# A new order of calls on every engine of a two-layer gated linear attention kernel, with 24 dummy matmuls and the residual load on another queue

## The chip, the cores and the metric

The kernel runs on the eight cores of one Trainium2 chip. Every core runs the same program on its own slice of the data; no core waits for another. The time is the device time of the slowest core in microseconds (us). A core has these engines: TensorE (PE in the profile; its weight loads are PEld), VectorE (DVE), ScalarE (ACT), GpSimd (POOL) and SyncE (SP). Each takes its own instructions strictly in order, and they wait for one another by semaphores. SP, ACT and POOL also issue DMA transfers on queues of their own.

## What is computed

The input x is 4 x 32 channels x 128 lines x 64 positions. Two layers follow each other, the first along the positions, the second along the lines. Each layer is

```python
def _gla(x, Wq, Wk, Wv, Wg1, Wg2, Wr, gn, Wo):       # x: unfolded tokens, D = 64
    q, k, v = x @ Wq * Dk ** (-0.5), x @ Wk, x @ Wv
    gk = log_sigmoid(x @ Wg1 @ Wg2) / 32.0
    gc = cumsum(gk, axis=2)                          # inside chunks of 32 tokens
    q_i, k_i = q * exp(gc), k * exp(-gc)
    A = where(mask, einsum('ncthd,ncshd->nchts', q_i, k_i), 0.0)
    ...                                              # plus a state carried from chunk to chunk
    o = o / sqrt(mean(o * o, -1, keepdims=True) + EPS) * gn
    r = x @ Wr
    return (o * (r * sigmoid(r))) @ Wo

u = _ln4d(x, gamma, beta)                            # LayerNorm over the 32 channels
g = _gla(_unfold(u), ...)                            # unfold: two neighbouring tokens, 64 numbers
y = _deconv1d(g, ct_w, ct_b) + x                     # and the same again on y, along the other axis
```

## The kernel before

**Tiles.** A core has one batch entry and half of the positions. A layer is cut into eight groups of 512 own tokens. Groups 0 to 7 are layer 0; each has two halves of 512 tokens of context (halves 0 to 15). Groups 8 to 15 are layer 1, with one half each (halves 16 to 23). Scores of a whole sequence are computed at once, and the decay is split off as q times exp(c) and k times exp(-c).

**Normalization.** LayerNorm runs in chunks, 0 to 3 for layer 0 and 4 to 7 for layer 1: mean_x (TensorE, a product with ones32), center (VectorE), square_x (ScalarE), var_x (TensorE), log_x and exp_x (ScalarE), norm_x (VectorE), split_hi (ScalarE), split_lo (VectorE). copy_hi and copy_lo write the first tokens straight into a token tile F; all other token tiles are filled by load_group (SP, L276 to L298), four DMAs each.

**One half kh.** project_z (L805, L806) gives the gate's logits. gate_exp (ScalarE L402), cap_gate (VectorE L593), gate_log (ScalarE L414), max_gate and split_gate_hi (VectorE) and split_gate_lo (GpSimd L345; VectorE for halves 0 and 16) turn them into two fp16 parts, which sum_gate adds up (TensorE, into pC). decay_exp_q and decay_exp_k (ScalarE L425, L431) and decay_q and decay_k (VectorE) make the decayed queries QI and keys ki out of project_q and project_k (L821, L822). project_v and copy_v (ScalarE L408) make the values. In layer 0 the queries are then spread to block-diagonal form by spread_q (SP L300 to L308), four DMAs per half, QI to Qbd; scores0 (L866) waits for them. Layer 1 has no spreading (scores1).

**One group g.** mask_scores (VectorE L643, L649), attend0 or attend1 (TensorE L900), square_o (ScalarE), mean_square (TensorE L923), log_ms (ScalarE); project_r (TensorE), exp_r, copy_r, sigmoid_log (ScalarE), cap_exp_r (VectorE L657), out_r and factor_log (VectorE), factor (ScalarE), gated_out (GpSimd L353). head0 or head1 (TensorE) is the output projection with the deconvolution, for one of nine pieces of groups; store (VectorE) adds the bias and the residual. store(0) to store(3) (L695) end layer 0 and read the residual XRES, which SP loads with a single DMA of 512 KB (L326); store(4) to store(8) (L704) end layer 1, and store_rows (SP) writes the output.

**Order.** Every engine has a list of calls written out by hand: SP from L316, GpSimd from L356, ScalarE from L484, VectorE from L718, TensorE from L964. A call waits on the semaphores that its data need, and everything that stands behind it on its engine waits with it. The lists interleave the steps of several halves and groups.

**Clock.** The profile lists the clock that the chip grants TensorE, in shares of the full 2.4 GHz; it is seen at full and at half speed. A helper for dummy matmuls exists (L766) but is called nowhere in this kernel:

```python
def keep_clock(count, bank):
    for _ in range(count):
        nc.tensor.matmul(bank[:, 0:P], ones32[:], ones32[:], start=True, stop=True)
```

The matmul is 128 x 128 by 128 columns in fp32, waits for nothing, signals nothing, and writes into a PSUM bank whose content is not needed then. A dummy must therefore stand behind the last reader of that bank; where the order does not say so, a wait is put ahead of it.

Of the kernel before, what the change touches and what calls it, by code (L numbers as in the profile page):

```python
# [55 lines left out]
DMA = 16  # L56
# [45 lines left out]
def build(nc, x, xres, const, layers, out):  # L102
    ctx = ExitStack()
    with ctx:  # L104
# [164 lines left out]
        def _(sp):  # L269
# [58 lines left out]
            load_group(10); load_group(11); load_group(12); load_group(13); load_group(14); load_group(15); store_rows(4)  # L328
            store_rows(5); store_rows(6); store_rows(7); store_rows(8)
# [3 lines left out]
        def _(pool):  # L333
# [26 lines left out]
            split_gate_lo(19); split_gate_lo(20); gated_out(8); split_gate_lo(21); gated_out(9); split_gate_lo(22)  # L360
            split_gate_lo(23); gated_out(10); gated_out(11); gated_out(12); gated_out(13); gated_out(14)

        @block.scalar
        def _(act):
# [120 lines left out]
            square_x(0); square_x(1); log_x(0); exp_x(0); log_x(1); exp_x(1); split_hi(0); copy_hi(0); split_hi(1)  # L485
            gate_exp(0); square_x(2); gate_log(0); copy_hi(1); log_x(2); gate_exp(1); gate_log(1); copy_v(0); exp_x(2)
            decay_exp_q(0); decay_exp_k(0); gate_exp(2); copy_v(1); gate_log(2); square_x(3); decay_exp_q(1); decay_exp_k(1)
            gate_exp(3); copy_v(2); gate_log(3); decay_exp_q(2); decay_exp_k(2); log_x(3); gate_exp(4); exp_x(3); gate_log(4)
            exp_r(0); copy_r(0); copy_v(3); split_hi(2); decay_exp_q(3); decay_exp_k(3); gate_exp(5); copy_v(4)
            sigmoid_log(0); gate_log(5); decay_exp_q(4); split_hi(3); decay_exp_k(4); gate_exp(6); copy_v(5); gate_log(6)  # L490
            square_o(0); exp_r(1); copy_r(1); copy_v(6); gate_exp(7); decay_exp_q(5); decay_exp_k(5); gate_log(7); copy_v(7)
            log_ms(0); gate_exp(8); decay_exp_q(6); decay_exp_k(6); gate_log(8); sigmoid_log(1); exp_r(2); copy_r(2)
            gate_exp(9); square_o(1); gate_log(9); copy_v(8); decay_exp_q(7); decay_exp_k(7); factor(0); gate_exp(10)
            decay_exp_q(8); decay_exp_k(8); gate_log(10); copy_v(9); exp_r(3); copy_r(3); log_ms(1); gate_exp(11)
            decay_exp_q(9); sigmoid_log(2); gate_log(11); decay_exp_k(9); square_o(2); gate_exp(12); decay_exp_q(10)
            decay_exp_k(10); copy_v(10); factor(1); sigmoid_log(3); copy_v(11); gate_log(12); exp_r(4); copy_r(4); copy_v(12)
            log_ms(2); gate_exp(13); decay_exp_q(11); decay_exp_k(11); square_o(3); factor(2); gate_log(13); decay_exp_q(12)
            decay_exp_k(12); log_ms(3); gate_exp(14); exp_r(5); copy_r(5); square_o(4); factor(3); gate_log(14); copy_v(13)
            sigmoid_log(4); log_ms(4); gate_exp(15); decay_exp_q(13); decay_exp_k(13); gate_log(15); square_o(5); factor(4)
            decay_exp_q(14); decay_exp_k(14); sigmoid_log(5); exp_r(6); copy_r(6); copy_v(14); decay_exp_q(15); sigmoid_log(6)  # L500
            square_x(4); decay_exp_k(15); log_ms(5); square_o(6); exp_r(7); copy_r(7); factor(5); sigmoid_log(7); log_x(4)
            copy_v(15); exp_x(4); log_ms(6); square_o(7); factor(6); last_sigmoid(7); log_ms(7); factor(7); split_hi(4)
            square_x(5); log_x(5); square_x(6); exp_x(5); log_x(6); exp_x(6); split_hi(5); split_hi(6); copy_hi(2)
            square_x(7); gate_exp(16); gate_log(16); copy_v(16); gate_exp(17); gate_log(17); decay_exp_q(16); decay_exp_k(16)
# [249 lines left out]
        def _(pe):  # L754
# [341 lines left out]
```

## Time and profile before

| | |
|---|---|
| time, median of 3 runs | 185.85 us (185.18 to 186.27) |
| time of the profiled execution | 186.25 us |
| its span on the slowest core (core 0) | 184.5 us |
| spans of the eight cores | 184.5, 183.7, 181.6, 183.4, 183.7, 182.8, 183.3, 182.5 us |
| mean granted clock of the eight cores | 0.95 to 0.974 |

The span goes from the first to the last instruction on a core; the time adds what lies around it, 1.8 us here. The profile is that of core 0. TensorE is busy for 86% of the span, VectorE for 82%, ScalarE for 73%, GpSimd for 27%; SP and the other queues only issue transfers. Milestones on core 0, by the start of the call on TensorE: project_z(0) at 14.9 us, project_z(3) at 25.8, head0(0) at 82.3, head0(3) at 104.3, project_z(16) (layer 1 begins) at 110.3, project_z(18) at 117.5, scores1(15, 1) at 171.3, end at 184.5.

### The profile page before, as it was taken

To read this page: it belongs to the slowest core of one execution; us is meant where nothing else is said; L and a number is where in the kernel's file an instruction comes from. 1 tells how busy PE (TensorE), PEld (TensorE's weight loads), DVE (VectorE), ACT (ScalarE), POOL (GpSimd) and SP (SyncE) were. 2 spreads that over 40 slices of the span, in tenths; PEclk is the share of its full clock that TensorE was granted. 3 is DMA by queue.
4 is the path that set the end of the run, shared out by engine and by line. 5 is a ranking of instruction groups with operands and counts; after the bars stand their busy time and mean duration, and the time that the engine had idled before them with its cause. 6 is when DMAs were issued, how large, how long until landed. Compare 5 with 4: busy or idle time off the path is not lost. (4 is left out here: it accounts for less than half of the span.)

```text
span 184.5 us, 5873 instructions; the slowest of 8 cores (181.6 to 184.5 us)
## 1 busy us (share of the span) xinstructions
PE 158.7 (86%) x2264; PEld 112.0 (61%) x2264; DVE 151.4 (82%) x272; ACT 134.2 (73%) x257; POOL 50.5 (27%) x49
## 2 busy tenths in 40 slices
PE   1986989999779799999999828799999999999940
PEld 1655767777457668774775427576676666656620
DVE  1379799999958889998698954799989898777995
ACT  2289799998939499896669574879877766864750
POOL 7500042222405253445102200222052326112220
PEclk9998899999999999999999975999999999999995
DMA  5911413332153144300110011100010000001011
GB/s 131 236 66 34 79 28 65 72 54 36 46 89 68 46 64 125 91 21 11 50 32 4 2 21 52 32 16 24 22 32 21 7 4 0 5 5 57 0 31 29
DMA packets 21596, 8.34 MB, mean 45 GB/s; under 512 B 17280, under 2 KB 20448, under 8 KB 21568
## 3 DMA queue, kind: packets, MB, share of 16 engines
q1 hardware_dynamic: 20976, 7.27, 17.5%
q0 software_dynamic: 176, 0.35, 0.8%
q10 hardware_dynamic: 416, 0.35, 0.8%
q8 instruction: 18, 0.29, 0.7%
q14 instruction: 10, 0.08, 0.2%
HBM read 2.52 MB, written 0.52 MB: 16 GB/s over the span
## 5 line engine op out<-in xcount | busy, mean ns | idle before, releaser
L345 POOL TENSOR_TENSOR gate_lo<-gate,gate_hi 128x512 f16<-128x512 f32 x22 | 26.6, 1210 | 83.7 <-DVE gate_hi L607 83.7
L353 POOL TENSOR_TENSOR og<-o_r,fac 128x512 f32<-128x512 f32 x14 | 17.9, 1278 | 42.6 <-ACT fac L481 19.7
L649 DVE TENSOR_TENSOR AT<-pAO,CONST 128x1024 f32<-128x1024 f32 x16 | 19.5, 1220 | 3.6 <-PE pAO L900 3.3
L402 ACT ACTIVATE gexp<-pGV 128x512 f32<-128x512 f32 x24 | 14.5, 603 | 9.4 <-PE pGV L806 9.2
L805 PE MATMUL pGV<-Whi,F 128*128 128x128 f16 x96 | 14.4, 230 | 8.0 <-DVE F L563 4.7
L600 DVE SCALAR_TENSOR_TENSOR gate<-pGV,gln 128x512 f32<-128x512 f32 x24 | 16.5, 687 | 4.1 <-ACT gln L414 3.9
L900 PE MATMUL pAO<-QI,ki 32*128 32x128 f32 x256 | 18.6, 282 | 0.9 <-DVE AT L649 0.7
L643 DVE TENSOR_TENSOR AT<-pAO,CONST 128x1024 f32<-128x1024 f32 x16 | 19.3, 1217 | 0.0
L866 PE MATMUL pAO<-Qbd,ki 128*64 128x128 f32 x256 | 16.8, 278 | 2.7 <-DMA Qbd<-QI 2.6
L900 PEld LDWEIGHTS pAO<-QI,ki 32*128 32x128 f32 x256 | 15.6, 186 | 5.7 <-issue 3.9
L635 DVE TENSOR_TENSOR ki<-pQK,ek 128x512 f32<-128x512 f32 x24 | 16.4, 685 | 2.1 <-ACT ek L431 1.6
L805 PEld LDWEIGHTS pGV<-Whi,F 128*128 128x128 f16 x96 | 9.7, 102 | 13.1 <-issue 9.5
L414 ACT ACTIVATE gln<-gcap 128x512 f32<-128x512 f32 x24 | 15.2, 632 | 2.3 <-DVE gcap L593 2.2
L866 PEld LDWEIGHTS pAO<-Qbd,ki 128*64 128x64 f32 x256 | 13.7, 136 | 5.0 <-DMA Qbd<-QI 4.0
L821 PE MATMUL pQK<-F,Whi 128*128 128x512 f16 (+1 forms) x48 | 16.7, 351 | 0.0
L822 PE MATMUL pQK<-F,Wlo 128*128 128x512 f16 (+1 forms) x48 | 16.6, 349 | 0.0
L425 ACT ACTIVATE eq<-pC 128x256 f32<-128x256 f32 (+1 forms) x24 | 10.8, 450 | 6.8 <-PE pC L853 6.8
L593 DVE TENSOR_SCALAR gcap<-gexp 128x512 f32<-128x512 f32 x24 | 10.2, 427 | 5.9 <-ACT gexp L402 5.7
L815 PE MATMUL pGV<-Whi,F 128*128 128x128 f16 x96 | 14.1, 227 | 0.9 <-ACT v L408 0.9
L806 PE MATMUL pGV<-Wlo,F 128*128 128x128 f16 x96 | 14.5, 231 | 0.0
L408 ACT ACTIVATE v<-pGV 128x512 f32<-128x512 f32 x24 | 14.4, 599 | 0.0
L431 ACT ACTIVATE ek<-pC 128x512 f32<-128x512 f32 x24 | 14.3, 594 | 0.0
(135 smaller groups left out, 395.1 us busy)
## 6 DMA issues: line engine op xcount, KB each, us to landing
Qbd<-QI SPq DMA_DIRECT2D x64, 32.0 KB, 1.9
X<-in_x SPq DMA_DIRECT2D x4, 260.0 KB, 6.0
F<-U0hi SPq DMA_DIRECT2D x14, 64.0 KB, 2.4
F<-U0lo SPq DMA_DIRECT2D x14, 64.0 KB, 2.5
XRES<-in_xres SPq DMA_DIRECT2D x1, 512.0 KB, 4.3
F<-U1hi SPq DMA_DIRECT2D x14, 32.0 KB, 1.9
F<-U1lo SPq DMA_DIRECT2D x14, 32.0 KB, 1.9
Wraw<-in_proj ACTq DMA_DIRECT2D x1, 256.0 KB, 7.4
```

Source lines behind the costliest of these rows:

```text
L345: nc.gpsimd.tensor_tensor(gate_lo[kh % 2][:], gate[kh % 2][:], gate_hi[kh % 2][:], ALU.subtract).then_inc(gate_lo_ready, 1)
L353: nc.gpsimd.tensor_tensor(og[:, g % PG, :], o_r[g % 2][:], fac[:], ALU.mult).then_inc(og_ready, 1)
L414: nc.scalar.activation(gln[kh % 2][:], gcap[kh % 2][:], ACT.Ln, bias=1.0).then_inc(gln_ready, 1)
L600: nc.vector.scalar_tensor_tensor(gate[kh % 2][:], pGV[:, 0], -1.0 / UW, gln[kh % 2][:], ALU.mult, ALU.max).then_inc(gate_ready, 1)
L635: nc.vector.tensor_tensor(ki[kh % NK][:], pK, ek[kh % 2][:], ALU.mult).then_inc(ki_ready, 1)
L643: nc.vector.tensor_tensor(to[:].rearrange("p (a w q) -> p a w q", w=2, q=OWN), pA[:, x, :].rearrange("p (a q) -> p a q", q=OWN).unsqueeze( ...
L649: nc.vector.tensor_tensor(to[:].rearrange("p (a t) -> p a t", t=P), pA.rearrange("p x (j t) -> p (x j) t", t=P), mask1.unsqueeze(1).broadc ...
L805: nc.tensor.matmul(pGV[:, 0, j], tok, Whi[n][:, 0, :], start=True, stop=False)
L821: nc.tensor.matmul(to, Whi[n][:, m, :], moving, start=True, stop=False)
L822: return nc.tensor.matmul(to, Wlo[n][:, m, :], moving, start=False, stop=True)
L866: a = nc.tensor.matmul(pA[w * WIN:(w + 1) * WIN, x, j * H * OWN:(j + 1) * H * OWN], ki[kh % NK][:, line * WIN:(line + 1) * WIN], Qbd[g % 2 ...
L900: a = nc.tensor.matmul(pA[:, i, t], ki[kh % NK][r, t], QI[g % 2][r, t], start=True, stop=True)
```

## The change

All five lists of calls are replaced. No compute call is added or taken away, but 24 dummies are put into TensorE's list, some waits ahead of them, and the DMA of the residual XRES goes from SP's list to GpSimd's. SP's list and GpSimd's, whole:

```diff
-            spread_q(0); spread_q(1); load_group(3); spread_q(2); spread_q(3); load_group(4); spread_q(4); spread_q(5)
-            load_group(5); load_group(6); spread_q(6); spread_q(7); spread_q(8); load_group(7); spread_q(9)
-            sp.dma_start(XRES[:, :], xres).then_inc(xres_in, DMA)
-            spread_q(10); spread_q(11); spread_q(12); spread_q(13); spread_q(14); spread_q(15); load_group(8); load_group(9)
...
+            spread_q(0); load_group(3); spread_q(1); spread_q(2); spread_q(3); load_group(4); spread_q(4); load_group(5)
+            spread_q(5); load_group(6); spread_q(6); spread_q(7); spread_q(8); spread_q(9); load_group(7); spread_q(10)
+            spread_q(11); spread_q(12); spread_q(13); spread_q(14); spread_q(15); load_group(8); load_group(9); load_group(10)
...
-            split_gate_lo(7); split_gate_lo(8); split_gate_lo(9); gated_out(0); split_gate_lo(10); gated_out(1)
-            split_gate_lo(11); split_gate_lo(12); gated_out(2); split_gate_lo(13); gated_out(3); split_gate_lo(14)
-            split_gate_lo(15); gated_out(4); gated_out(5); gated_out(6); split_gate_lo(17); split_gate_lo(18)
...
+            split_gate_lo(7); split_gate_lo(8); gated_out(0); split_gate_lo(9); split_gate_lo(10); split_gate_lo(11)
+            gated_out(1); split_gate_lo(12); gated_out(2); split_gate_lo(13)
+            pool.dma_start(XRES[:, :], xres).then_inc(xres_in, DMA)
+            split_gate_lo(14); gated_out(3); split_gate_lo(15); gated_out(4); gated_out(5); gated_out(6); split_gate_lo(17)
...
```

ScalarE and VectorE, the places that differ most (copy_hi(2), decay_exp_q(0) and (16); weights_lo(1) and cap_exp_r(15); weights_hi(1) and prepare_sums(1) go in the same way from two earlier places to behind center(4)):

```diff
-            gate_exp(0); square_x(2); gate_log(0); copy_hi(1); log_x(2); gate_exp(1); gate_log(1); copy_v(0); exp_x(2)
-            decay_exp_q(0); decay_exp_k(0); gate_exp(2); copy_v(1); gate_log(2); square_x(3); decay_exp_q(1); decay_exp_k(1)
...
-            square_x(5); log_x(5); square_x(6); exp_x(5); log_x(6); exp_x(6); split_hi(5); split_hi(6); copy_hi(2)
-            square_x(7); gate_exp(16); gate_log(16); copy_v(16); gate_exp(17); gate_log(17); decay_exp_q(16); decay_exp_k(16)
...
+            split_hi(1); gate_log(0); copy_hi(1); square_x(2); gate_exp(1); copy_v(0); gate_log(1); decay_exp_q(0)
+            decay_exp_k(0); log_x(2); gate_exp(2); copy_v(1); gate_log(2); decay_exp_q(1); decay_exp_k(1); square_x(3)
+            exp_x(2); gate_exp(3); copy_v(2); gate_log(3); decay_exp_q(2); log_x(3); decay_exp_k(2); exp_x(3); gate_exp(4)
...
+            split_hi(6); square_x(7); copy_hi(2); gate_exp(16); gate_log(16); copy_v(16); log_x(7); gate_exp(17)
+            decay_exp_q(16); gate_log(17); decay_exp_k(16); copy_v(17); exp_x(7); gate_exp(18); copy_v(18); gate_log(18)
...
-            weights_lo(1); out_r(6); cap_exp_r(7); mask_scores(7, 0); mask_scores(7, 1); factor_log(6); norm_x(4); out_r(7)
...
-            mask_scores(15, 0); cap_exp_r(15); factor_log(13); out_r(14); mask_scores(15, 1); store(5); factor_log(14)
...
+            split_lo(4); store(2); store(3); center(6); weights_lo(1); norm_x(5); center(7); norm_x(6); split_lo(5)
...
+            factor_log(13); out_r(14); cap_exp_r(14); mask_scores(15, 1); store(5); cap_exp_r(15); factor_log(14); out_r(15)
```

TensorE's list, with the dummies and the waits that come with them (the parts between are reordered in the same way; the new list alone, but for the lines that begin with -):

```diff
-            mean_x(2); multiply_head(0, pHead[0]); multiply_gate(1, pO)
-            project_z(0); project_v(0); multiply_head(1, pHead[1]); var_x(2); project_z(1)
...
+            mean_x(2)
+            pe.wait_ge(wraw_ready[0], 1)
+            keep_clock(2, pC); multiply_head(0, pHead[0])
             pe.wait_ge(w_ready[0], 1)
+            project_z(0); multiply_gate(1, pO); project_v(0)
+            pe.wait_ge(xln_ready, 2)
+            keep_clock(1, pQ); project_k(0); keep_clock(1, pQ); multiply_head(1, pHead[1]); project_z(1); keep_clock(4, pQ)
             pe.wait_ge(tri_ready[0], 1)
+            sum_gate(0, 0); var_x(2); project_q(0); project_v(1); project_z(2)
...
+            mean_x(3); keep_clock(1, pA[:, 0]); sum_gate(1, 0); project_v(2); project_k(1); keep_clock(1, pA[:, 0])
+            project_q(1); project_z(3); keep_clock(2, pA[:, 0]); var_x(3); sum_gate(2, 0); project_v(3); project_k(2)
+            keep_clock(1, pA[:, 0]); project_q(2); project_z(4); project_r(0, 3)
             pe.wait_ge(xln_ready, 4)
+            keep_clock(1, pO); scores0(0, 0); project_k(3); project_q(3); sum_gate(3, 1); project_z(5); scores0(0, 1)
...
+            sum_gate(5, 2); scores0(1, 1); sum_gate(6, 2); mean_square(0); project_z(8)
+            pe.wait_ge(v_ready, 7)
+            keep_clock(1, pGV1); project_r(2, 7); scores0(2, 0); project_q(6); project_v(7); project_k(6); project_z(9)
+            project_q(7); sum_gate(7, 3); attend0(1, 0); attend0(1, 1); scores0(2, 1); project_z(10); project_v(8)
...
+            attend0(4, 1); scores0(5, 1); scores0(6, 0); project_z(15); sum_gate(13, 6); project_k(13); project_v(14)
+            mean_square(4); sum_gate(14, 6); project_q(14)
+            pe.wait_ge(at_ready, 12)
+            head0(0); attend0(5, 0); attend0(5, 1); project_r(6, 15); project_k(14); project_q(15)
...
-            mean_x(5); head0(2); head0(3); var_x(5)
+            mean_x(5); keep_clock(1, pA[:, 1]); head0(2); head0(3); var_x(5)
...
+            mean_x(6); keep_clock(3, pA[:, 1])
             pe.wait_ge(o_r_ready, 8)
             mean_x(7); var_x(6)
...
+            project_z(16); project_q(16); keep_clock(2, pA[:, 1]); var_x(7); project_v(16); project_z(17)
...
+            sum_gate(16, 8); project_k(16); project_v(17); project_q(17); project_z(18)
             pe.wait_ge(xln_ready, 8)
+            keep_clock(1, pO); project_v(18); scores1(8, 0); sum_gate(17, 8); project_k(17); project_z(19); project_v(19)
...
-            project_r(15, 24); scores1(15, 0); attend1(14)
...
+            head1(4); scores1(14, 1); project_r(14, 24); mean_square(13); scores1(15, 0); attend1(14)
             pe.wait_ge(v_ready, 24)
+            head1(5); scores1(15, 1); mean_square(14)
             pe.wait_ge(r_raw_ready, 15)
+            project_r(15, 24); attend1(15)
             pe.wait_ge(y_ready, 5)
+            head1(6); keep_clock(1, pA[:, 1])
             pe.wait_ge(msln_ready, 15)
+            mean_square(15); keep_clock(1, pA[:, 1])
```

## Rows read from the trace of the kernel before

**Rows 1.** Page head: the span, and each engine's busy us, share and instructions.

```profile
span 184.5 us, 5873 instructions; the slowest of 8 cores (181.6 to 184.5 us)
...
PE 158.7 (86%) x2264; PEld 112.0 (61%) x2264; DVE 151.4 (82%) x272; ACT 134.2 (73%) x257; POOL 50.5 (27%) x49
```

**Rows 2.** Stretches: from:to, length, busy PE, PEld, DVE, ACT, POOL, clock, DMA.

```profile
25.80:51.00 25.20, 23.26 (x391) 17.84 (x389) 24.95 (x48) 23.57 (x47) 8.46 (x7) 1.00 0.26 52
51.00:104.30 53.30, 50.53 (x884) 35.56 (x884) 46.02 (x78) 40.80 (x80) 17.18 (x15) 1.00 0.24 52
110.30:117.50 7.20, 5.85 (x46) 4.73 (x46) 3.44 (x7) 3.77 (x7) 0.00 (x0) 0.63 0.21 55
117.50:171.30 53.80, 51.92 (x704) 35.41 (x704) 46.72 (x72) 39.37 (x77) 14.96 (x12) 1.00 0.06 17
...
46.00:64.00 18.00, 14.32 (x258) 10.90 (x248) 15.29 (x30) 12.85 (x26) 5.87 (x5) 1.00 0.32 62
```

**Rows 3.** Timeline of TensorE: start, duration, call, [wait before it and its releaser].

```profile
51.02 1.09 PE L866 MATMUL pAO<-Qbd,ki 128*64 128x128 f32 x16 [0.76 <-DMA Qbd<-QI]
```

**Rows 4.** Timeline of SP's queue: x8 are two spread_q, x2 half a load.

```profile
23.64 5.85 SPq L308 DMA_DIRECT2D Qbd<-QI  x8
29.53 1.31 SPq L298 DMA_DIRECT2D F<-U0hi  x2
...
32.25 5.55 SPq L308 DMA_DIRECT2D Qbd<-QI  x8
...
41.70 8.04 SPq L308 DMA_DIRECT2D Qbd<-QI  x8
```

**Rows 5.** DMA between 42.2 and 45.1: queue packets, MB, share; issues, KB, landing.

```profile
q8 instruction: 1, 0.02, 4.8%
...
Qbd<-QI SPq DMA_DIRECT2D x3, 32.0 KB, 3.9
```

**Rows 6.** DMA issues of the whole run: count, KB each, median us to landing.

```profile
Qbd<-QI SPq DMA_DIRECT2D x64, 32.0 KB, 1.9
...
XRES<-in_xres SPq DMA_DIRECT2D x1, 512.0 KB, 4.3
...
Wraw<-in_proj ACTq DMA_DIRECT2D x1, 256.0 KB, 7.4
Wraw<-in_proj POOLq DMA_DIRECT2D x1, 256.0 KB, 8.3
```

**Rows 7.** Timeline of TensorE at 42.4: mean_square and the call behind it.

```profile
42.44 1.02 PE L923 MATMUL pAO<-osq,ones 128*128 128x512 f32 x2
43.40 0.39 PE L821 MATMUL pQK<-F,Whi 128*128 128x512 f16 x1
```

**Rows 8.** Timeline of ScalarE: gate_log(1) and decay_exp_q(0).

```profile
20.80 0.63 ACT L414 ACTIVATE gln<-gcap 128x512 f32<-128x512 f32 x1 [0.49 <-DVE gcap L593]
...
22.34 0.38 ACT L425 ACTIVATE eq<-pC 128x256 f32<-128x256 f32 x1
```

**Rows 9.** The tile XRES: duration ns min/median/max, first and last start.

```profile
L695 DVE SCALAR_TENSOR_TENSOR Y<-pAO,cols,XRES x2: 433/774/1115, 85.9 to 105.3; 128x512 f32<-128x512 f32 x1, 128x128 f32<-128x128 f32 x1
L326 SPq DMA_DIRECT2D XRES<-in_xres x1: 582/582/582, 70.6 to 70.6; - x1
```

**Rows 10.** Groups of GpSimd's instructions: busy us, mean ns, idle before.

```profile
L248 POOL DMA_DIRECT2D Wraw<-in_proj x1 | 0.6, 560 | 0.0
```

**Rows 11.** Matmuls of project_z at L806 between 110 and 114.9.

```profile
L806 PE MATMUL pGV<-Wlo,F x8: 314/314/314, 110.3 to 114.6; 128*128 128x128 f16 x8
```

**Rows 12.** The same matmuls between 64 and 100.

```profile
L806 PE MATMUL pGV<-Wlo,F x15: 219/219/219, 63.9 to 81.2; 128*128 128x128 f16 x15
```

**Rows 13.** Timeline of ScalarE: square_x(7).

```profile
109.99 0.31 ACT L372 ACTIVATE xsq<-xc 128x128 f32<-128x128 f32 x1
```

**Rows 14.** Timeline of VectorE: cap_exp_r(15).

```profile
171.12 0.42 DVE L657 TENSOR_SCALAR ecap<-er 128x512 f32<-128x512 f32 x1
```

**Rows 15.** Spreads into Qbd issued between 71.2 and 76.5.

```profile
DMA to landing us min/median/max: 1.9/2.7/3.5
```

More of the change, by code:

```diff
@@ L489, in _ @@
[L489 to L498, printed above, removed]
@@ L981, in _ @@
             pe.wait_ge(e_ready[1], 1)
-            mean_x(3); project_q(0); project_k(0); project_z(2); project_v(1); project_v(2); sum_gate(1, 0); project_q(1)
-            project_k(1); project_z(3); var_x(3); project_q(2); sum_gate(2, 0); project_k(2); project_v(3); project_z(4)
-            scores0(0, 0); project_r(0, 3); project_q(3)
+            mean_x(3); keep_clock(1, pA[:, 0]); sum_gate(1, 0); project_v(2); project_k(1); keep_clock(1, pA[:, 0])
+            project_q(1); project_z(3); keep_clock(2, pA[:, 0]); var_x(3); sum_gate(2, 0); project_v(3); project_k(2)
@@ L985, in _ @@
+            keep_clock(1, pA[:, 0]); project_q(2); project_z(4); project_r(0, 3)
             pe.wait_ge(xln_ready, 4)
-            scores0(0, 1); sum_gate(3, 1); project_v(4); project_z(5); project_k(3); sum_gate(4, 1); attend0(0, 0)
-            attend0(0, 1); scores0(1, 0); project_z(6); project_v(5); project_k(4); project_r(1, 5); project_v(6)
-            scores0(1, 1); project_q(4); project_z(7); sum_gate(5, 2); project_v(7); project_q(5); mean_square(0)
-            project_k(5); sum_gate(6, 2); project_z(8); project_v(8); attend0(1, 0); attend0(1, 1); project_q(6)
@@ L990, in _ @@
-            project_r(2, 7); project_k(6); project_z(9); scores0(2, 0); scores0(2, 1); sum_gate(7, 3); project_k(7)
-            project_q(7); project_z(10); sum_gate(8, 3); mean_square(1); project_v(9); project_r(3, 9); project_k(8)
-            project_q(8); project_v(10); project_z(11); sum_gate(9, 4); project_q(9); attend0(2, 0); attend0(2, 1)
-            scores0(3, 0); scores0(3, 1); project_z(12); sum_gate(10, 4); project_q(10); project_k(9); scores0(4, 0)
-            project_v(11); project_r(4, 11); project_k(10); mean_square(2); project_v(12); project_k(11); project_q(11)
@@ L995, in _ @@
-            project_z(13); sum_gate(11, 5); attend0(3, 0); attend0(3, 1); scores0(4, 1); project_q(12); sum_gate(12, 5)
-            project_v(13); mean_square(3); project_k(12); project_z(14); project_r(5, 13); attend0(4, 0); attend0(4, 1)
-            scores0(5, 0); scores0(5, 1); mean_square(4); sum_gate(13, 6); project_q(13); project_z(15); attend0(5, 0)
-            attend0(5, 1); head0(0); project_k(13); sum_gate(14, 6); project_v(14); mean_square(5); project_r(6, 15)
-            project_q(14); project_k(14)
+            keep_clock(1, pO); scores0(0, 0); project_k(3); project_q(3); sum_gate(3, 1); project_z(5); scores0(0, 1)
@@ new lines, in _ @@
+            sum_gate(8, 3); mean_square(1); project_q(8); project_k(7); project_r(3, 9); attend0(2, 0); attend0(2, 1)
+            project_v(9); project_z(11); project_q(9); sum_gate(9, 4); project_k(8); scores0(3, 0); scores0(3, 1)
+            project_z(12); project_k(9); sum_gate(10, 4); project_v(10); mean_square(2); project_q(10); project_r(4, 11)
+            project_k(10); project_z(13); scores0(4, 0); scores0(4, 1); attend0(3, 0); attend0(3, 1); sum_gate(11, 5)
+            project_q(11); project_z(14); project_v(11); project_k(11); project_q(12); sum_gate(12, 5); mean_square(3)
@@ L1003, in _ @@
-            attend0(6, 0); attend0(6, 1); project_r(7, 16); scores0(7, 0); scores0(7, 1)
+            mean_x(4); sum_gate(15, 7); project_v(15); mean_square(5); project_k(15); project_r(7, 16); scores0(6, 1)
+            scores0(7, 0); attend0(6, 0); attend0(6, 1); scores0(7, 1); var_x(4)
             pe.wait_ge(r_raw_ready, 8)
@@ L1032, in _ @@
+            project_r(12, 22); project_z(23); scores1(12, 1); attend1(11); project_v(22); sum_gate(22, 13); scores1(13, 0)
+            mean_square(11); project_k(22); project_r(13, 23); project_q(22); attend1(12); scores1(13, 1); project_v(23)
+            sum_gate(23, 14); project_k(23); project_q(23); mean_square(12); scores1(14, 0); attend1(13)
             pe.wait_ge(gate_ready, 24)
-            head1(4); scores1(14, 1); mean_square(13)
+            head1(4); scores1(14, 1); project_r(14, 24); mean_square(13); scores1(15, 0); attend1(14)
```

143 lines of the change are left out of this document (71 added, 72 removed).

## The prediction

> **What bounds the kernel now.** I read the page's head first, then the busy times by stage, then the waits inside the stage that idles, then the queue that it waits for.
>
> The cores finish between 181.6 and 184.5 us with the same program, and the slowest sets the time [rows 1]. So what differs from core to core (DMA) matters as much as the order itself. TensorE is busy for 158.7 us and VectorE for 151.4 [rows 1]. By stage, layer 0 from project_z(3) to head0(3) takes 78.5 us, in two windows of 25.2 and 53.3, with TensorE busy for 23.26 + 50.53 = 73.8 of them; layer 1 takes 53.8, with TensorE busy for 51.92 [rows 2]. Both long stages are TensorE's, and a new order can win only its idle time: 4.7 us in layer 0 and 1.9 in layer 1. Of the first, 18.00 - 14.32 = 3.7 lie between 46 and 64 us [rows 2]. There TensorE stands at scores0(2,1) for the spread queries [rows 3].
>
> That leads to SP. Two spread_q calls (8 issues) took 5.85, 5.55 and 8.04 us, and half a load_group (2 issues) 1.31, so 2.7 for a whole one [rows 4]. SP's first eight calls from 23.64 on end at 49.7 with short pauses. The 8.04 contains a stretched issue: in its window one packet of the instruction queue passes, and the spreads land after 3.9 us [rows 5], where the median is 1.9 [rows 6]. So SP is nearly a bound of layer 0 as well.
>
> **The change part by part.** Every compute call stays; the busy time of each engine does not change, save for 24 dummies.
>
> *Dummies.* A dummy is one fp32 matmul of 128 columns. The one of 512 columns in mean_square goes from start to the next start in 43.40 - 42.44 = 0.96 us [rows 7], so a dummy costs a quarter, 0.25, at the full clock and twice that at half. Ten stand before project_z(3), five more before scores0(2,1), one between mean_x(5) and head0(2), five at the layer boundary, one at the start of layer 1 and two in the tail. In front of ready work they cost their time: I charge the six of layer 0 with 1.5 us and the one of layer 1 with 0.25. The first ten stand in TensorE's waits for copy_lo and gate_lo, the one before head0(2) in that for gated_out(6), the two of the tail before matmuls that wait for square_o(15) and store(6); without that cover they would cost 2.5, 0.25 and 0.5.
>
> *Start.* gate_log(1) began at 20.80, and decay_exp_q(0) only at 22.34, behind copy_v(0) and exp_x(2) [rows 8]. Now exp_x(2) is behind it, and the gate chain of half 0 starts a little earlier, so that the query half 0 and with it spread_q(0) come about 0.75 earlier, at 22.9. The four dummies ahead of sum_gate(0) take the gain from the rest of the chain, so project_z(3) I leave at 25.8: 0, bounds -0.7 and +0.5.
>
> *Layer 0.* Two limits. TensorE: 73.8 + 1.5 = 75.3 us against 78.5, so -3.2 if it never waits. SP: spread_q(0) to (5) are three of the pairs, 5.85 + 5.55 + 8.04 = 19.4, and load_group(3) to (5), all three now ahead of spread_q(5), are 8.1. From 22.9 that ends at 50.4, and the last issue, begun at 49.8, lands 1.9 later, at 51.7. scores0(2,1), which started at 51.02 [rows 3], therefore starts 0.7 later than before, with the same TensorE work behind it as before but for one dummy. After it, the waits that were there, 53.30 - 50.53 = 2.8 [rows 2], shrink: between spread_q(5) and (6) stands one load instead of two, and XRES leaves SP, 0.58 [rows 9]. But load_group(7), for project_z(14), and spread_q(12), for the early scores0(6,0), now arrive just in time: of the 2.8 I keep 1.5. That gives 0.7 - 1.3 + 0.25 = -0.3 by SP. The dummy counts only if head0(2) is ready, so I keep it in. The stretched issues fall differently on each core, so the truth lies between the two limits: I take -1.0, nearer to SP, whose rows are direct.
>
> *XRES.* A transfer of 512 KB on GpSimd's queue, behind split_gate_lo(13) and ahead of split_gate_lo(14), which sum_gate(14) needs. The issue of a weight load of half that size cost GpSimd 0.56 us [rows 10], and GpSimd is busy for 50.5 of 184.5 [rows 1]: hidden, and 0.6 on sum_gate(14) if not. It landed after 4.3 us from SP; the same 256 KB of weights landed after 7.4 from ScalarE's queue and 8.3 from GpSimd's [rows 6], so GpSimd's queue adds 0.9. Issued near 73, it is there by 79; store(0) reads it first, at 85.9 [rows 9]. Cost 0.
>
> The Trainium skill (SBUF — State Buffer, section A bandwidth-pool intuition that's wrong) speaks against this: a DMA of GpSimd's queue waits for its descriptors while VectorE holds the port that both share, and one of 620 ns took 3100. An estimate by that ratio of five makes 21 us of the 4.3, which would bring store(0) some 8 us late and the sum to +6, near 192. The two weight rows show no such ratio; I give it 0.02.
>
> *Boundary.* The granted clock is 0.63 in the mean between 110.3 and 117.5 [rows 2]. A matmul of project_z took 314 ns there [rows 11] against 219 at full clock [rows 12], and a whole project_z of eight about 1.0 us against 0.6, so project_z(16) and (17), both on the chain, give back 0.4 each if the dummies hold the clock: -0.8. Against it: copy_hi(2) now follows square_x(7), 0.3 [rows 13]; three dummies stand ahead of mean_x(7) and var_x(6), of which I put 0.2 on the chain; and decay_exp_q(16) now stands ahead of gate_log(17) and waits for sum_gate(16), some 0.5. Sum +0.2, bounds -0.8 (the three edits hidden, but for the 0.3 partly) and +1.0 (clock not held).
>
> *Layer 1.* project_r(15) goes behind scores1(15,1), project_q(17) ahead of project_z(18), 0.45 each; one dummy joins: -0.65. Of the 1.9 of idle I take 0.4 off, as VectorE and ScalarE have slack there, 46.72 and 39.37 busy of 53.8 [rows 2]: -1.05, bounds -2.5 and +1.2 (idle doubled).
>
> *Tail.* cap_exp_r(15), 0.42 us of which about 0.1 overlaps [rows 14], moves from ahead of mask_scores(15,1) to behind store(5), into VectorE's closing run without pauses: +0.25.
>
> *New waits of TensorE.* v_ready 7 before a dummy and project_r(2), with scores0(2,0) queued behind; xln_ready 2 before project_k(0); wraw_ready before multiply_head(0); at_ready 12 before head0(0), with attend0(5) behind. The first three name calls that end before TensorE arrives, the fourth one that attend0(5,1) needs too: 0, and 0.5 for the fourth if VectorE is late.
>
> **Sum.** 0 - 1.0 + 0.2 - 1.05 + 0.25 = -1.6. The profiled execution has a span of 184.5 and a time of 186.25, so 182.9 and 184.65; it lies 0.4 above the median of 185.85, to which the same difference gives 184.2.
>
> **Rivals.**
> A. TensorE never waits in layer 0 (-3.2) and loses 1.0 of its idle in layer 1 (-1.65), boundary and tail as above: -4.4, 181.5. For it: another core reaches its end 2.9 us earlier [rows 1]. Against it: SP's sum. Chance 0.20.
> B. The dummies don't do what they are for: the clock falls all the same. +0.8 at the boundary, and at the start the four dummies before sum_gate(0) at 0.5 each, so that +0.5 reaches project_z(3): 185.5, no change. For it: between var_x(6) and project_z(16) no dummy stands, and there TensorE idles now. Chance 0.20.
> C. Slower: XRES meets spread_q(12). It is issued near 73 us, when SP is at spread_q(10) to (12); where it ran before, the spreads landed after 2.7 us in the median and up to 3.5 [rows 15]. Thirteen spreads at the mean of the pairs (3.2 each) and five loads (2.7) bring SP to the end of spread_q(12) near 78, landing near 79.5, and TensorE gets to scores0(6,0) about then, with some 24 us of layer 0 behind it (project_z(15), sum_gate(13) next). Two microseconds more of landing count in full: layer 0 -0.3 + 2.0, layer 1 -0.65, boundary and tail +0.45: +1.5, 187.3. It decides from half a microsecond of extra landing over SP's own limit. Chance 0.14. The Trainium skill (DMA: Bandwidth & Descriptors, section Issuing engines are not separate DMA queues) says that another issuer saves only the sequencer's time and that the transfers interleave on the same engines.
>
> **How the numbers follow.** The forecast, 184.2 with 1.2 either side, has 0.44. A measurement of this kernel tells about 0.5% from no change: 184.9 to 186.8 is "same". Faster: most of the forecast (0.37) and A: 0.57. Same: B, the upper end of the forecast and a little of C: 0.28. Slower: most of C and the late XRES: 0.15. The range leaves out the ends of A and C: 181.4 to 187.0.
>
> **What would show it.** Right: project_z(3) near 25.8; scores0(2,1) near 51.7 and still waiting for the spread; no wait at scores0(3,1); head0(3) near 103.3; 52.7 from project_z(18) to scores1(15,1) and 13.4 from there to the end. Full clock through the boundary speaks for the dummies, half clock for B; a wait of 2 us at scores0(6,0) for C; SP's issues without stretching for A. Wrong would be a new wait of TensorE for ScalarE or VectorE that no row of the old order can show.

## The result, and the profile after

The new kernel takes 187.33 us in the median of 15 runs (186.18 to 188.33), the old one 186.10 in 15 runs: a ratio of 1.0069 with an interval of 1.0045 to 1.0092, 0.7% slower. Forecast were 184.2 and a range of 181.4 to 187.0. The profiled execution took 186.9 us. Ratios and intervals, here and below, leave out executions in which the cores of one die show a lower clock and run longer.

Head of the page, which is that of core 2, the slowest now; it answers to [rows 1]:

```profile
span 185.1 us, 5969 instructions; the slowest of 8 cores (179.5 to 185.1 us)
...
PE 161.3 (87%) x2312; PEld 117.6 (64%) x2312; DVE 153.4 (83%) x272; ACT 134.5 (73%) x257; POOL 51.6 (28%) x50
```

Spans and mean clocks of three of its cores:

```profile
core 0: 184.6 us, clock 0.968
core 1: 179.5 us, clock 0.986
core 2: 185.1 us, clock 0.982
```

The cores now lie 5.6 us apart, where they lay 2.9 apart. To see where the time went, I take the start of the same calls on TensorE's timeline of all eight cores, and the mean of the cores (us; the last column is the slowest core's span):

| kernel | to project_z(0) | to scores0(2,1) | to head0(3) | to project_z(18) | to the end | sum | slowest |
|---|---|---|---|---|---|---|---|
| before | 14.57 | 35.57 | 53.35 | 12.93 | 66.76 | 183.2 | 184.5 |
| after | 14.47 | 37.57 | 53.04 | 13.32 | 65.15 | 183.5 | 185.1 |

Layer 1 with the tail won 1.6 us, and the stretch from project_z(0) to scores0(2,1) lost 2.0. Of these, 0.4 lie ahead of project_z(3) (11.25 us behind project_z(0) before, 11.62 now). Behind it, the wait at scores0(2,1) grows from 0.4 to 1.3 us in the mean of the cores; in the other 0.7 stand five dummies, and sum_gate(7) and project_q(7) in place of project_v(8). Core 0 of the new kernel by stage, which answers to [rows 2] (columns as there):

```profile
27.00:53.41 26.41, 24.49 (x405) 19.37 (x402) 25.48 (x47) 24.82 (x50) 8.97 (x8) 1.00 0.32 61
53.41:106.35 52.94, 50.33 (x885) 36.33 (x885) 47.14 (x77) 40.46 (x79) 17.48 (x15) 1.00 0.20 46
112.29:119.48 7.19, 4.86 (x52) 3.52 (x53) 4.07 (x8) 4.63 (x10) 0.00 (x0) 1.00 0.20 53
119.48:171.10 51.62, 50.80 (x703) 35.33 (x703) 45.44 (x70) 37.65 (x73) 15.12 (x12) 1.00 0.06 18
```

scores0(2,1) on TensorE's timeline of core 0, which answers to [rows 3]:

```profile
53.41 0.77 PE L866 MATMUL pAO<-Qbd,ki 128*64 128x128 f32 x10 [1.81 <-DMA Qbd<-QI]
```

SP's queue on core 0, which answers to [rows 4]; the last spread is spread_q(5):

```profile
41.63 3.40 SPq L308 DMA_DIRECT2D Qbd<-QI  x4
45.08 1.30 SPq L298 DMA_DIRECT2D F<-U0hi  x2
46.43 1.33 SPq L298 DMA_DIRECT2D F<-U0lo  x2
47.86 2.47 SPq L308 DMA_DIRECT2D Qbd<-QI  x4
```

The four issues of spread_q(5) themselves, and the DMA queues from 47.8 to 53.4 on core 0:

```profile
DMA to landing us min/median/max: 1.8/1.9/3.6
...
q1 hardware_dynamic: 1857, 0.34, 34.1%
q8 instruction: 1, 0.02, 1.3%
```

SP is on time: spread_q(5) is through at 50.3, as the forecast had it (50.4). Three of its four DMAs land after 1.8 to 1.9 us. The fourth takes 3.6, and one packet of the instruction queue passes in that stretch (it starts at 51.0 and lasts 1.2). So on six of eight cores, where spread_q(5) lands 2.7 to 3.9 us after its last issue, TensorE waits 1.5 to 2.2 us; on cores 1 and 4 it lands after 1.8 to 1.9, and nothing waits.

A second stall has no releaser at all. TensorE's waits on core 2 from 60 to 80 us (in total, times, longest), and its timeline:

```profile
PE pAO L885 <- issue: 1.6, 1, 1.6
PE pGV L805 <- DVE gate L600: 0.7, 1, 0.7
...
69.40 0.98 PE L885 MATMUL pAO<-AT,v 128*32 128x64 f32 x55
71.97 0.33 PE L885 MATMUL pAO<-AT,v 128*32 128x64 f32 x9 [1.59 <-issue]
```

TensorE stops inside attend0(3,1), after 55 of the 64 matmuls of attend0(3,0) and attend0(3,1), on five cores (0.5 to 1.6 us). On these cores the packet of the instruction queue ahead of it starts some 90 to 130 TensorE instructions later in the program than on the other three (at 1526 to 1554 against 1427 to 1437).

### The profile page after: what moved, and what is told of

It is laid out like the page before. It is cut to its first block and busy times, and to the rows that moved or that the text cites. A ratio compares the mean times of both kernels' runs of the same rounds, so it can differ in the third digit from the quotient of the medians.

```text
span 185.1 us, 5969 instructions; the slowest of 8 cores (179.5 to 185.1 us)
## 1 busy us (share of the span) xinstructions
PE 161.3 (87%) x2312; PEld 117.6 (64%) x2312; DVE 153.4 (83%) x272; ACT 134.5 (73%) x257; POOL 51.6 (28%) x50
## 5 line engine op out<-in xcount | busy, mean ns | idle before, releaser
L352 POOL TENSOR_TENSOR og<-o_r,fac 128x512 f32<-128x512 f32 x14 | 18.4, 1316 | 38.5 <-ACT fac L481 17.0
L805 PE MATMUL pGV<-Whi,F 128*128 128x128 f16 x96 | 13.7, 223 | 6.5 <-ACT F L396 2.8
L593 DVE TENSOR_SCALAR gcap<-gexp 128x512 f32<-128x512 f32 x24 | 11.9, 497 | 3.3 <-ACT gexp L402 2.8
L462 ACT ACTIVATE osq<-pAO 128x512 f32<-128x512 f32 x16 | 9.6, 599 | 6.4 <-PE pAO L885 4.6
L815 PE MATMUL pGV<-Whi,F 128*128 128x128 f16 x96 | 13.8, 224 | 0.0
L816 PE MATMUL pGV<-Wlo,F 128*128 128x128 f16 x96 | 13.7, 223 | 0.0
```

Of the source, the lines that this page charges most:

```text
L352: nc.gpsimd.tensor_tensor(og[:, g % PG, :], o_r[g % 2][:], fac[:], ALU.mult).then_inc(og_ready, 1)
L805: nc.tensor.matmul(pGV[:, 0, j], tok, Whi[n][:, 0, :], start=True, stop=False)
```

## The experiments

Theory A: SP's new list (load_group(5) ahead of spread_q(5)) costs layer 0; layer 1 gained. Theory B: the dummies' TensorE time is what costs. Theory C came up with the first four runs: the packets of the instruction queue come at fixed counts of TensorE instructions, so whatever adds instructions moves them against the program, and one that meets an urgent spread makes it late. Ratios are against the old kernel on the same chip, each with its interval; stretches are means of the eight cores, as in the table above.

**One layer's order alone.** Every list is cut at project_z(16) (ScalarE gate_exp(16), VectorE cap_gate(16), GpSimd split_gate_lo(17), SP load_group(8)), and old and new halves are joined.

> The order of before up to project_z(16) on every engine, the new order from there on (5 of the 24 dummies, XRES on SP). Theory A, the loss sits in layer 0 and comes from SP's list, while layer 1 gained: project_z(18) to the end 65.2 us as in the new kernel instead of 66.8, project_z(3) to head0(3) 77.7 as before, so 1.6 faster than before, a ratio of 0.991. Theory B, the loss is what the dummies cost wherever they stand, and the gain of layer 1 belongs to an earlier layer 0 that keeps VectorE and ScalarE ahead: within 0.5 us of before, ratio 0.997 to 1.003.

> The new order up to project_z(16) on every engine (19 dummies, XRES on GpSimd's queue), the order of before from there on. Theory A: all of the loss and none of the gain: scores0(2,1) starts 25.9 us behind project_z(3) on the mean of the cores instead of 24.3, layer 1 takes 66.8 from project_z(18) to the end: some 2.5 to 3 us slower than before, ratio 1.015. Theory B: slower by the 19 dummies' share only, 1 us, ratio 1.005.

Layer 1 alone: 185.09 us, 0.990 (0.986 to 0.994). Its stretch is 65.14 us, the same 1.6 below before as in the full change. Core 0 from project_z(18) to scores1(15,1):

```profile
117.03:168.68 51.65, 50.97 (x702) 35.25 (x703) 45.47 (x70) 37.71 (x73) 15.16 (x12) 1.00 0.06 18
```

TensorE idles for 0.7 of it where it idled for 1.9 [rows 2]. The gain is layer 1's own, and this version beats both kernels. Layer 0 alone: 188.45, 1.0077 (1.0050 to 1.0104), between the two forecasts, with 38.35 us to scores0(2,1). So the loss is layer 0's, but for 0.4 us at the boundary. The halves do not add up to the change: -1.0% and +0.8%, where both together have +0.7%. On the mean of the cores they nearly do (-1.4 and +1.5 us against +0.35), on the slowest core, which sets the time, they do not.

**SP's old list in the new kernel.**

```diff
-            spread_q(0); load_group(3); spread_q(1); ... load_group(5); spread_q(5); load_group(6) ...
+            spread_q(0); spread_q(1); load_group(3); ... spread_q(5); load_group(5); load_group(6) ...
-            spread_q(9); load_group(7); spread_q(10)
+            load_group(7); spread_q(9); spread_q(10)
```

> The new kernel with SP's list as it was (load_group(5) behind spread_q(5), load_group(3) behind spread_q(1), load_group(7) ahead of spread_q(9)); XRES stays on GpSimd's queue. Theory A: scores0(2,1) starts 2 us earlier on the mean of the cores, some of which project_z(10) and project_z(11) lose again, as their load now comes later: 1 to 1.5 us faster than the new kernel, about 186. The stall of TensorE inside attend0(3,1) (0.5 to 1.6 us on five of eight cores, with no releaser) goes too if it comes from load_group(7) following spread_q(9) without a pause. Theory B: no change, 187.3.

1.0132 (1.0100 to 1.0164). scores0(2,1) comes 1.25 us earlier (36.32; 2 were expected), but 56.68 follow instead of 53.04. TensorE's waits on core 3 from 24 to 106:

```profile
PE pAO L866 <- DMA Qbd<-QI: 4.2, 4, 3.2
PE pGV L805 <- DMA F<-U0lo: 1.3, 1, 1.3
```

The 3.2 stand at scores0(4,1), which TensorE's new list has early and for which spread_q(9) now comes behind a load. Theory A falls in its part on SP: TensorE's new list needs SP's new list.

**The dummies away, or without their time.**

```diff
-            keep_clock(...)                                  # all 24
...
-                    nc.tensor.matmul(bank[:, 0:P], ones32[:], ones32[:], start=True, stop=True)
+                    nc.tensor.matmul(bank[0:4, 0:4], ones32[:, 0:4], ones32[:, 0:4], start=True, stop=True)
```

> The new kernel without its 24 dummies. Theory A: the dummies in front of scores0(2,1) stand ahead of a wait for the spread queries and so are free, the clock at the start and at the boundary falls again for 3.4 to 6.8 us, and the time moves by less than 0.7 us either way. Theory B: each dummy in front of ready work costs 0.25 us; without them the kernel is 1.5 to 2.5 us faster, 185.2 or below.

> The new kernel with all 24 dummies cut to 4 x 4 (four weight columns, four moving columns): as many TensorE instructions in the same places, hardly any TensorE time. Theory C, the dummies' instructions move the 16 KB packets of the instruction queue against the program, so that one passes while spread_q(5) is in flight: scores0(2,1) still waits 1.5 to 2 us on most cores and the spread still lands 2.7 to 3.9 us after its last issue, as in the new kernel; time 187 to 188. Theory B, it is the TensorE time of the dummies: no wait there, landing 1.9 us, as without dummies; time 186.7 or below.

> A second look at the new kernel with dummies of 4 x 4, for its trace. Theory C: scores0(2,1) waits 1.5 to 2 us on most cores and spread_q(5) lands 2.7 to 3.9 us after its last issue, as in the new kernel. Theory B: no wait, landing 1.9 us, as without dummies.

Without dummies 0.9987 (0.9956 to 1.0017): 0.8% better than with them, as B has it. With dummies of next to no time, though, 1.0123 (1.0078 to 1.0169), no better than with full ones. Core 2 with the tiny dummies: the dummies on pAO, the wait at scores0(2,1), the landing of spread_q(5):

```profile
L769 PE MATMUL pAO<-ones 128*4 128x4 f32 x30 | 2.3, 167 | 0.0
...
PE pAO L866 <- DMA Qbd<-QI: 2.2, 1, 2.2
...
DMA to landing us min/median/max: 1.8/1.9/3.9
```

Five of eight cores wait so. The tiny dummies do not hold the clock (project_z(3) comes 12.2 us behind project_z(0), 12.1 without dummies, 11.6 with full ones), so the whole time does not decide between the theories. The stretch from project_z(3) to head0(3) does: 76.9 us without dummies, 79.0 with full ones, 79.6 with tiny ones. Theory B falls: most of this loss is not the time of the dummies.

**Idle instructions at the start.** n matmuls of 4 x 4 ahead of mean_x(0), four TensorE instructions each, with their weight loads. TensorE waits for the input there anyway.

```diff
+            def shift_fetches(count):
+                for _ in range(count):
+                    nc.tensor.matmul(pC[0:4, 0:4], ones32[:, 0:4], ones32[:, 0:4], start=True, stop=True)
...
             pe.wait_ge(ones_ready, 1 + PG)
+            shift_fetches(15)
```

> The new kernel without dummies, but with 15 matmuls of 4 x 4 ahead of mean_x(0), where TensorE waits for the input anyway: 60 TensorE instructions, as many as the 15 dummies ahead of scores0(2,1) have, and no more work from there on. Theory C, it is the position of the instruction queue's packets against the program: the fourth or fifth packet passes again while spread_q(5) is in flight, the spread lands 2.7 to 3.9 us after its last issue on most cores instead of 1.9, scores0(2,1) waits 1 to 2 us, and the time is 1 to 2 us above the kernel without dummies. Theory B: no change against the kernel without dummies, landing 1.9 on all cores.

Timeline of TensorE on core 0 at the start, and below it the landing of spread_q(5) and the wait at scores0(2,1):

```profile
1.64 0.90 PE L773 MATMUL pC<-ones 128*4 128x4 f32 x30 [1.64 <-DVE ones L717]
3.46 1.23 PE L778 MATMUL pAO<-X,ones 128*128 128x260 f32 x2 [0.92 <-DMA X<-in_x]
...
DMA to landing us min/median/max: 1.9/2.3/3.5
...
PE pAO L870 <- DMA Qbd<-QI: 2.5, 1, 2.5
```

The input is still waited for, so the 15 matmuls cost no time where they stand. Yet the ratio goes from 0.9987 to 1.0123 (1.0073 to 1.0174). The same stretch in the kernel without dummies and without the shift, the spread of core 0 from its first issue to its landing, has no packet of the instruction queue in it:

```profile
q1 hardware_dynamic: 1185, 0.25, 37.2%
...
DMA to landing us min/median/max: 1.8/1.8/2.0
```

No core waits over 0.3 us there, against five of eight that wait 1.7 to 2.5 with the shift (36.75 us to scores0(2,1) against 38.15). This decides for theory C. The other traces bear it out. In 17 traces of eight cores each, the last issue of spread_q(5) lands 72 times after 2.4 us or more, and 64 times within 1.9. In all of the 72, a packet of the instruction queue is under way at that issue or starts within 1.9 us of it. Of the 64, 48 see no packet before the landing, and 16 one that starts 1.6 us or more after the issue.

The same in two other kernels, with 15 and 30 in front of layer 1's new order alone, and 30 and 45 in front of the full change:

> The old order up to project_z(16), the new one for layer 1, and the same 15 matmuls of 4 x 4 ahead of mean_x(0). Theory C: the landing of spread_q(4) and spread_q(5) changes (1.9 on some cores, over 3 on others than without the shift), and the time moves by 0.3 to 1.5 us, either way, though no work was added where TensorE is busy. Theory B: within 0.3 us of layer 1's new order alone.

> As the run before the last, with 30 matmuls of 4 x 4 (120 instructions). Theory C: another position of the packets, so another set of late spreads and another time, 0.3 to 1.5 us away from layer 1's new order alone, either way. Theory B: later than it by what the matmuls take beyond the 2 us of waiting at the start, 0 to 1 us, with the spreads landing as there.

> The new kernel with 30 matmuls of 4 x 4 (120 instructions) ahead of mean_x(0), where TensorE waits for the input. Theory C, the new kernel's loss in layer 0 hangs on the position of the instruction packets: the packet that meets spread_q(5) passes some 3 us earlier, ahead of it, the spread lands after 1.9 us, scores0(2,1) does not wait, and project_z(0) to scores0(2,1) falls from 37.6 to 36.5 or less; the time moves by 0.5 to 2 us, down unless another packet now meets a spread that is just as late. Theory B, the order itself is slower whatever the position: the same 37.6 and the same time.

> As the run before with 45 matmuls (180 instructions, 4 us of tiny matmuls against 2 us of waiting, so up to 2 us later at project_z(0), as far as the input is not later still). Theory C: again another set of late spreads; net of the later start, a time that differs from the run before by over 0.5 us. Theory B: the same as the new kernel plus the later start.

Layer 1 alone goes from 0.990 to 1.0063 (1.0027 to 1.0099) with 15 and to 1.0026 (0.9996 to 1.0055) with 30: 3.0 and 2.3 us, more than the 0.3 to 1.5 that theory C had given. Here the loss is behind scores0(2,1): 55.3 and 55.7 us to head0(3) instead of 52.9. Core 0's waits for spreads from 24 to 106, with none and with 30:

```profile
PE pAO L870 <- DMA Qbd<-QI: 1.6, 2, 1.0
```

```profile
PE pAO L874 <- DMA Qbd<-QI: 3.2, 3, 2.4
```

The 2.4 is at scores0(3,1), which waits 1.9 to 2.4 on all eight cores. The new kernel goes the other way: from 1.0069 to 0.9993 (0.9963 to 1.0023) with 30 and to 1.0005 (0.9977 to 1.0032) with 45. With 30, seven of eight cores no longer wait over 1 us at scores0(2,1) (36.48 to it, forecast was 36.5 or less), and core 0 has 1.8 us of waits for spreads left:

```profile
PE pAO L870 <- DMA Qbd<-QI: 1.8, 2, 1.0
```

Core 2 is the one that still waits, for 3.4, and its span is 185.1 where the others end at 180.2 to 182.4. On that chip the mean core of this kernel ends at 182.0 and the slowest at 184.7 over its runs, those of the old kernel at 183.0 and 184.6: a microsecond won on the mean core, nothing on the time.

With 45 five cores wait 2.3 to 2.9 us at scores0(2,1) again, and yet the time is the same, where theory C had given over 0.5 us of difference. That forecast missed. The profiled execution is not typical of this kernel: its mean core ends at 183.3, and those of its 12 executions lie between 181.1 and 183.3 with a mean of 182.2. How late spread_q(5) is in the others stays open.

**Where dummies stand, and XRES.**

```diff
-            mean_x(6)                                        # e8, f3: into layer 1's new order alone
+            mean_x(6); keep_clock(3, pA[:, 1])
-            mean_x(2); multiply_head(0, pHead[0])            # e8 only
+            mean_x(2); keep_clock(2, pC); multiply_head(0, pHead[0])
-            project_v(0); multiply_head(1, pHead[1]); var_x(2); project_z(1)
+            project_v(0); keep_clock(2, pQ); multiply_head(1, pHead[1]); var_x(2); project_z(1); keep_clock(4, pQ)
...
-            pool.dma_start(XRES[:, :], xres).then_inc(xres_in, DMA)      # e7: into the new kernel
+            sp.dma_start(XRES[:, :], xres).then_inc(xres_in, DMA)        # ahead of spread_q(10)
```

e6 keeps the new kernel's dummies at the start and from mean_x(6) on, f4 those from mean_x(6) on alone.

> The new kernel without the six dummies between project_z(3) and head0(2); the ten at the start and the eight from the boundary on stay. Theory C: the packet passes some 0.7 us later against the program than in the new kernel, still close to spread_q(5), so the wait at scores0(2,1) shrinks on some cores only: 0.5 us gained, 187.4. Theory B: layer 0 is as fast as without dummies (41 us from scores0(2,1) back to project_z(3) and on as there), and start and boundary keep their clock: 1.5 us faster than the new kernel, 186.3 or below.

> The new kernel without the 16 dummies ahead of mean_x(6), with the eight from there on. Theory C: layer 0 as without dummies (spread_q(5) lands after 1.9 us, no wait at scores0(2,1)), project_z(16) to project_z(18) 7.4 us instead of 8.1: 0.5 us faster than without dummies, ratio 0.995 against before. Theory B (what counts is TensorE time in layer 0): the same figure, so this run does not tell the two apart; it prices the boundary's dummies in the new order.

> The old order up to project_z(16) with eight dummies at the start (ahead of multiply_head(0), behind project_v(0) and behind project_z(1)) and three at the boundary (behind mean_x(6)), then the new order for layer 1. If a held clock is worth time: project_z(0) to project_z(3) falls from 10.9 to 11.6 us to 10.5 or below on the cores that keep full speed, project_z(16) to project_z(18) from 7.6 to 7.2: 0.5 us faster than with layer 1's new order alone. If both stretches are bounded by ScalarE and VectorE: no gain there, and the packets of the instruction queue fall elsewhere, within 0.7 us of it either way.

> The old order up to project_z(16) with only three dummies added, behind mean_x(6), then the new order for layer 1. These dummies stand behind the last spread, so no packet moves ahead of one. If the clock at the boundary is worth time: project_z(16) to project_z(18) falls from 7.6 to 7.3 us, ratio 0.988 to 0.990 against before. If not: as layer 1's new order alone, 0.990.

> The new kernel with the DMA of XRES back on SP's list, ahead of spread_q(10). If the move to GpSimd's queue did what it is for: spread_q(10) lands 1.5 us later than in the new kernel and SP issues 0.6 us more, which is hidden in part: 0 to 0.6 us slower than the new kernel. If GpSimd's queue costs (a late XRES, a late sum_gate(14)): faster by up to 0.6 us. In both cases store(0) does not wait for XRES.

e6: 1.0104 (1.0036 to 1.0173); three cores wait 1.9 to 2.2 at scores0(2,1), five do not. That is C's "some cores", but the gain expected did not come. f4: 0.9990 (0.9950 to 1.0031), no core waits over 0.4 us there, and project_z(16) to project_z(18) takes 7.27 instead of 8.06 us. e8: 0.9942 (0.9906 to 0.9978). The clock is held at the start on seven of eight cores, where core 0 goes from the first of these lines (layer 1 alone) to the second (e8) between project_z(0) and project_z(3):

```profile
14.55:25.44 10.89, 9.18 (x82) 6.93 (x83) 9.29 (x22) 9.63 (x19) 1.16 (x1) 0.84 0.32 56
```

```profile
14.66:25.03 10.37, 9.03 (x94) 7.47 (x95) 9.20 (x22) 9.63 (x19) 1.15 (x1) 1.00 0.33 55
```

Half a microsecond at full speed, and yet no gain in time: TensorE then waits 0.9 to 2.1 us for the spread queries at scores0(1,0) on seven cores (on three of layer 1 alone), and 53.46 us follow scores0(2,1) instead of 52.92. spread_q(5) lands 2.8 us or more after its last issue on all eight cores, but in this order scores0(2,1) waits 0.4 at most. f3, three dummies behind the last spread, takes project_z(16) to project_z(18) from 7.60 to 7.26: 185.11 us, 0.9935 (0.9901 to 0.9970), beside 0.990 without them not to be told apart. e7: 1.0075 (1.0041 to 1.0109) against 1.0069: XRES may stand on either queue.

## Why the prediction was wrong

Differences to the old kernel by stage, in us, on the mean of the cores of one execution each (not all on the same chip):

| kernel | project_z(0) to project_z(3) | to head0(3) | to project_z(18) | to the end |
|---|---|---|---|---|
| forecast | 0 | -1.0 | +0.2 | -0.8 |
| new kernel | +0.37 | +1.31 | +0.39 | -1.61 |
| without dummies (e3) | +0.87 | -0.79 | +1.07 | -1.45 |
| with 30 idle matmuls in front (f1) | +0.10 | +0.24 | +0.32 | -1.63 |
| layer 1's new order alone (e1) | -0.38 | +0.08 | +0.58 | -1.62 |

*Layer 0, the failed step:* "the last issue, begun at 49.8, lands 1.9 later, at 51.7". The issue began at 49.7 on core 0; the landing took 3.6. I took the median of all spreads for one spread in a known place. The rows that warned were there: [rows 5] show a packet of the instruction queue beside a landing of 3.9. I put it down to what differs from core to core. It hangs on the count of TensorE instructions as well, and the 15 dummies ahead of scores0(2,1) add 60 of these. On the mean of the cores project_z(3) to scores0(2,1) grew by 1.6 where I had 0.7. That is 0.9 of the 2.3 us by which layer 0 is off. Another 0.7 came behind scores0(2,1), and 0.7 I had put in myself, when I went from -0.3, the sum by SP, to -1.0. Without dummies, and with spread_q(5) punctual on all cores, the new order wins 0.8 in layer 0 behind project_z(3). But it loses 0.9 at the start and 1.1 at the boundary there, so a late spread is not the whole account: that kernel has 0.9987, and layer 1's new order alone 0.990.

*Behind scores0(2,1)* I had 1.05 us less; measured are 0.3 less (53.04 against 53.35). The old waits went, but three new ones came that I did not have: 0.7 for the gate at project_z(12) (on six of the eight cores), 0.3 to 0.9 at scores0(7,1), and the stall in attend0(3,1).

*Start.* spread_q(0) was to come 0.75 us earlier. It comes at 23.3 in the mean of the cores, against 23.4. On cores 0 and 4 the half clock lasts 6.8 us and lies over the dummies ahead of sum_gate(0): there project_z(3) is 13.1 us behind project_z(0), and 11.1 to 11.3 on the others. Four cores keep full speed up to project_z(3). Without dummies all eight fall to half speed, and the stretch takes 12.1 us in the mean instead of 11.6. So the dummies hold the clock at some cores' starts, and rival B is half true.

*Boundary.* +0.2 forecast, +0.4 measured. Up to project_z(16) nothing changes (5.94 us behind head0(3), 5.91 before): copy_hi(2) and the three dummies ahead of mean_x(7) cost nothing there, as TensorE waits 2.8 us for the copies into F in both kernels. From project_z(16) to project_z(18) the cores take 7.03 us before, 7.38 now and 8.06 without dummies. So the dummies give back 0.7, near the 0.8 that I had for a held clock, though six cores still run at half speed for 3.4 to 6.9 us around there. The order without them costs 1.0, which is the sum that I had against it, but not by its terms. One term is project_q(17), which moved into this stretch; on core 0 another is a wait of 1.5 for a load ahead of project_z(17). Core 0 shows the clock: 7.28 us at 0.63 before [rows 2], 7.19 at 1.00 now, and without dummies

```profile
109.50:117.70 8.20, 7.46 (x48) 5.40 (x49) 4.30 (x9) 4.88 (x10) 0.00 (x0) 0.50 0.19 49
```

*Layer 1 and tail.* -0.8 forecast, -1.6 measured; only the direction was right. I counted -0.65 as won by two calls that leave the stretch and a dummy that joins it. But project_q(17) only went to the boundary and project_r(15) to the tail, and neither of those sums charged it. What is won is idle time: on core 0 it falls from 1.9 us to 0.8 up to scores1(15,1), where I had taken 0.4 off, and the tail takes project_r(15) in and still grows by 0.3 only (13.17 to 13.50 on the mean of the cores). TensorE's busy time in the stretch falls by 1.1 (51.92 to 50.80).

*XRES.* Cost 0, right. In the new kernel, core 0, it is issued at 80.1, not near 73, and store(0) reads it at 88.7:

```profile
L695 DVE SCALAR_TENSOR_TENSOR Y<-pAO,cols,XRES x2: 439/776/1114, 88.7 to 107.3; 128x512 f32<-128x512 f32 x1, 128x128 f32<-128x128 f32 x1
L358 POOL DMA_DIRECT2D XRES<-in_xres x1: 587/587/587, 80.1 to 80.1; - x1
...
DMA to landing us min/median/max: 3.7/3.7/3.7
```

It lands after 3.7, against 4.3 from SP [rows 6]; on the eight cores after 3.5 to 3.9, against 3.7 to 4.4. The slowdown by a shared port that the Trainium skill tells of (SBUF — State Buffer, section A bandwidth-pool intuition that's wrong) does not show here. By that section of the Trainium skill the transfer is held until VectorE's instruction ends, so my ratio of five on the whole 4.3 us was no fair estimate of it. Nor does rival C show: its 187.3 is near the time measured, but spread_q(12) lands after 1.8 to 1.9 us on seven of eight cores, and with XRES back on SP the time is the same.

*From one core to the time.* I added all terms on the profile of one core. The mean core lost 0.35 us (183.19 to 183.54), the time 1.23. I put the rest down to the spread of the cores, since a packet meets a spread on some of them only, and the slowest of eight sets the time. How much of the 1.23 it is I cannot split, as the profiled execution is one of 15.

## What to carry to other kernels

Where a queue of small transfers is as tight as the compute, a different number of instructions on TensorE can move the time without any work: here by 0.6 to 1.6%, up or down. So before a new order is judged, run it with a few dozen idle instructions ahead of its first wait, and compare best with best. Put dummies behind the last transfer that something waits for, not ahead of it. And judge by all cores: a gain on the mean core is lost if one core in eight has bad luck.

## What the runs showed of the hardware

The 16 KB packets of the instruction queue q8, 18 in a run, come at nearly the same count of TensorE instructions in every kernel: the one in question at 990 to 1060 (counted over the profile's matmuls and weight loads) in most cores of the new kernel, of that without dummies and of that with the shift, and between 945 and 1037 in the median of the cores in all 17 traces. With 30 and 45 idle matmuls in front of the new kernel there are 19 packets on every core. From this I take it to be TensorE's program; no run shows that directly.

Over the 512 spread issues of the old kernel's eight cores, an SP issue takes 0.58 us in the mean where no such packet passes during it, and 1.02 where one does (101 of them). A landing takes 2.01 where no packet passes between 1.2 and 1.9 us after the issue, and 2.56 where one does (147). In the new kernel it is 0.58 and 0.84, 1.93 and 2.51. The Trainium skill (DMA: Bandwidth & Descriptors, section Queues, rings and completion order) has each DMA engine take turns between its queues by whole packets. By that, the share of a spread on one engine waits for a packet, most of which take 0.9 to 1.5 us, and the spread with it. The profile agrees roughly in size: on the six late cores of the new kernel the last issue of spread_q(5) lands 0.9 to 2.0 us later than on the two others, beside packets of 1.0 to 1.5. On which engine a packet runs it does not tell.

Why the packet comes 4 to 5 us late on the five cores of the new kernel on which TensorE stops in attend0(3,1), and whether that is what stops it, stays open. The stall goes in the kernel without dummies, with SP's old list and with the shift of 30, and comes back in the kernel without dummies with that of 15. A late packet alone does not make it: without dummies the packet is as late on two cores, and TensorE does not stop there.
